# Other whole-kernel instruction orders for a recommender tower, with 19 native pairs for 26

### What does this kernel compute?

```python
e = jnp.stack([tbl_f[ids[:, f]] for f in range(32)], axis=1)      # 1024 x 32 fields x 16
def cin(x, Ws, bs):                                               # three layers, 128 outputs each
    x0 = h = x
    xs = []
    for i in range(3):
        z = (x0[:, :, None, :] * h[:, None, :, :]).reshape(B, F * G, E)
        y = relu(einsum('oc,bce->boe', Ws[i], z) + bs[i][None, :, None])
        if i != 2:
            half = y.shape[1] // 2
            x_keep, h = y[:, :half, :], y[:, half:, :]
        else:
            x_keep, h = y, y
        xs.append(x_keep)
    return sum(concatenate(xs, axis=1), axis=2)                   # 1024 x 256
h = concatenate([cin(e, [W0, W1, W2], [b0, b1, b2]), dense_ctx], axis=1)   # 1024 x 272
h = maximum(h @ W_top1 + b_top1, 0.0)                             # 512
h = maximum(h @ W_top2 + b_top2, 0.0)                             # 256
y = h @ W_top3
```

### What was edited?

The four lists that give each engine its order are replaced. Counted in the lists: native pairs 26 to 19 (wide ones 14 to 9, narrow ones 12 to 10), split pairs 54 to 61, low parts on VectorE 15 to 22 (wide 10 to 13, narrow 5 to 9), low parts on GpSimd 39 in both (wide 24 to 26, narrow 15 to 13). Products, layer-0 work, relus, sums and gathers are the same in number; their places differ. Nothing else in the kernel is edited: which pairs have split and which native weights (0 to 6, and 2, 4, 7) comes out the same.

```diff
--- before.py
+++ after.py
@@ -51,38 +51,38 @@
 
 
 DVE_ORDER = """
-sA xA qA aA lA bA sB w1 xB z1A2 z1A3 qB z1A0 z1A1 lB z1A4 d1A0 z1A5 aB z1A6 sC z1A7 d1A6 bB xC w2 z2A3 z2A4
-z2A2 z2A7 qC z2A6 z2A0 aC lC z2A5 bC z2A1 z1B0 z1B3 z1B1 d1B0 z1B5 z1B6 z1B2 z1B4 sD z1B7 xD z1C2 z1C3 sE qD
-lD z1C0 z1C1 aD z1C4 z1C5 z2B0 z2B2 d1C5 z1C6 bD z1C7 z2B4 xE d1C4 z2B5 z2B1 d2B4 z2B6 z2C1 qE d2B6 z2B3
-d2C1 z2C0 lE z2B7 z2C6 aE z2C4 z1D2 z1D3 bE d2C6 z1D1 z1D0 z2C5 z2C2 z1D4 z1D5 z2C7 z2C3 z1D6 z1D7 d1D6 z1E2
-z1E3 z1E1 z1E0 z1E5 z1E4 z2D0 z2D5 z1E7 z2D2 d1E5 z1E6 z2D3 z2D6 z2D1 z2D7 d2D1 z2E5 d2D6 z2E4 z2E7 z2E0
-z2E3 z2D4 z2E6 z2E2 z2E1 d2E6 d2E1
+sA xA qA aA lA bA w1 sB xB z1A2 z1A3 z1A0 z1A1 qB z1A4 z1A5 lB d1A5 z1A6 z1A7 aB w2 sC bB xC z2A3 z2A6 z2A4
+z2A7 z2A2 z2A0 z2A5 d2A6 qC z2A1 z1B1 aC lC z1B0 bC z1B3 d1B0 z1B2 z1B6 z1B5 d1B3 z1B4 z1C2 d1B5 z1C3 z1C0
+z1C1 sD d1C3 xD z1C4 z1C5 qD sE z1B7 z1C7 z1C6 aD lD z2B0 z2B2 xE z2B1 z2B4 bD z2B5 z2B6 z2C1 z2B3 d2B2 d2B1
+qE z2C0 lE aE z2C6 z2B7 bE z1D2 z1D1 d1D2 z1D4 z1D3 z1D0 d2C6 z1D6 z1D5 z2C5 z2C7 z1D7 z2C2 d2C5 d1D5 z2C3
+z2C4 z2D5 z2D0 z2D2 d2D5 z1E2 z1E3 d2C2 z1E1 z1E5 d1E2 z2D3 z1E7 z1E0 z1E4 z2D6 z1E6 d1E0 d2D3 d1E6 z2D1
+z2D7 z2E5 z2E4 z2E7 z2E0 z2E3 d2E5 z2E2 z2D4 z2E6 d2E0 z2E1 d2E6 d2E1
 """.split()
 
 
 PE_ORDER = """
-eA fA gA uA vA tA eB N1A2 H1A3 fB H1A0 H1A1 L1A3 tB N1A4 L1A0 H1A5 gB L1A1 uB N1A7 L1A6 H1A6 L1A5 vB eC N2A4
-N2A2 H2A3 fC N2A7 H2A6 H2A0 gC tC uC vC L2A0 L2A3 H2A5 H2A1 L2A6 L2A1 H1B0 L2A5 L1B0 H1B1 H1B3 H1B5 H1B6
-N1B4 H1B2 L1B5 L1B3 eD N1C2 L1B2 fD N1B7 L1B1 tD H1C3 L1B6 H1C0 gD uD H1C4 L1C0 H1C5 H2B0 L1C5 H2B2 L1C3
-H1C1 L1C1 vD N1C7 L1C4 L1C6 L2B0 H1C6 eE H2B5 L2B2 L2B4 H2B4 L2B5 H2B6 fE H2B1 L2B6 H2C1 H2B3 L2B1 L2C1 tE
-H2C0 N2B7 uE H2C6 gE L2B3 L2C0 N2C4 N1D2 L2C6 H1D3 H1D1 vE L1D3 H1D0 L1D1 N2C2 N1D4 H1D5 N2C7 H1D6 H2C3 L1D5
-L2C5 L1D0 H2C5 L2C3 L1D6 N1D7 H1E3 H1E1 L1E3 H1E0 N1E2 N1E4 H1E5 L1E1 H2D0 N1E7 L1E0 N2D2 L2D0 H1E6 H2D5
-L2D5 H2D3 L1E6 H2D6 L1E5 N2D7 L2D3 L2D1 H2D1 H2E5 L2D6 N2E4 L2E5 N2E7 H2E0 H2E3 top N2D4 L2E3 N2E2 L2E0 L2E6
-H2E1 H2E6 L2E1
+eA fA gA uA vA tA eB H1A2 H1A3 H1A0 L1A2 N1A4 H1A5 fB L1A5 L1A1 L1A0 N1A7 H1A6 H1A1 gB L1A6 tB uB L1A3 vB eC
+H2A3 N2A4 N2A7 L2A3 N2A2 H2A6 H2A0 H2A5 fC L2A0 L2A6 H2A1 L2A5 H1B1 gC uC tC vC L2A1 H1B0 L1B0 H1B3 L1B1
+H1B2 H1B6 L1B3 H1B5 L1B2 H1B4 N1C2 L1B5 L1B6 H1C3 L1B4 H1C0 H1C1 L1C3 L1C0 eD N1C4 L1C1 fD H1C5 N1B7 L1C5
+N1C7 gD uD tD H2B0 H1C6 H2B2 L1C6 H2B1 H2B4 L2B0 vD L2B4 eE H2B5 H2B6 L2B2 L2B1 fE H2B3 H2C1 H2C0 uE tE gE
+L2B3 N2B7 L2C1 L2B6 L2C0 L2B5 vE H2C6 H1D2 L1D2 H1D1 H1D4 H1D3 L1D1 L2C6 H1D0 L1D4 H1D6 H1D5 L1D0 N2C7 H2C5
+L1D6 N1D7 L1D3 L1D5 H2C2 L2C5 N2C4 H2C3 L2C3 L2C2 H1E2 L2D5 L2D2 L2D0 H1E3 N1E4 N1E7 L1E3 L1E2 H2D5 H2D0
+H1E0 H2D2 L1E0 H2D3 H1E5 H1E1 H1E6 L2D3 L1E6 H2D6 L1E1 L1E5 N2D7 L2D6 H2E5 top N2E7 N2E4 L2D1 L2E5 H2E3 N2E2
+L2E3 H2E0 H2D1 H2D4 L2E0 H2E6 H2E1 L2D4 L2E6 L2E1
 """.split()
 
 
 ACT_ORDER = """
-xA cA tA w1 xB r0A cB h1A3 tB h1A0 h1A1 h1A5 h1A6 w2 xC r1A r0B cC h2A3 tC h2A6 h2A0 h2A5 h2A1 h1B0 r0C r2A
-h1B1 h1B3 h1B5 h1B6 h1B2 xD cD tD h1C3 h1C0 h1C1 r1B h1C4 h1C5 h2B0 h2B2 xE h1C6 r0D h2B4 h2B5 r1C cE h2B6
-h2B1 tE h2C1 h2B3 h2C0 h2C6 r2B h1D3 h1D1 h1D0 h2C5 r0E h1D5 h2C3 h1D6 h1E3 r2C h1E1 h1E0 r1D h1E5 h2D0 h2D5
-h1E6 h2D3 h2D6 h2D1 r1E h2E5 h2E0 h2E3 h2E6 r2D h2E1 r2E
+xA cA tA w1 r0A xB h1A2 h1A3 cB h1A0 h1A1 tB h1A5 h1A6 w2 xC r1A h2A3 r0B cC h2A6 h2A0 h2A5 tC h2A1 h1B1
+h1B0 h1B3 r2A r0C h1B2 h1B6 h1B5 h1B4 h1C3 h1C0 h1C1 xD cD h1C5 tD r1B h1C6 xE h2B0 h2B2 h2B1 h2B4 r1C h2B5
+h2B6 r0D cE h2B3 h2C1 tE h2C0 h2C6 r2B h1D2 r0E h1D1 h1D4 h1D3 h1D0 h1D6 h1D5 h2C5 h2C2 r1D h2C3 h2D5 h2D0
+h2D2 h1E3 h1E2 r2C h1E0 h2D3 h1E5 h1E1 h1E6 h2D6 r1E h2D1 h2E5 h2E0 h2E3 h2D4 h2E6 h2E1 r2D r2E
 """.split()
 
 POOL_ORDER = """
-gA1 gB1 gA3 gB7 gC2 gD1 gC5 l1A3 gC1 gD1 l1A1 l1A5 gD1 gE2 gD2 S1A gD1 l2A3 l2A6 l2A0 gD1 l2A5 l2A1 gE1 gD1
-gE1 S2A l1B3 l1B5 l1B2 l1B1 l1B6 l1C3 l1C0 S1B l1C1 l2B0 l1C6 l2B2 l2B5 S1C l2B1 l2B3 l2C0 S2B l1D3 l1D1
-l1D0 l2C5 l1D5 l2C3 l1E3 S2C l1E1 l1E0 l2D0 l2D5 l1E6 l2D3 S1D l2E5 S1E l2E0 l2E3 S2D
+gA3 gB2 gA1 gB3 gC1 gB3 gD1 gC6 l1A2 l1A1 gD1 l1A0 gC1 l1A6 l1A3 gE1 gD1 gE2 l2A3 gD2 l2A0 l2A5 l2A1 gD1 S1A
+gD2 l1B1 S2A l1B2 l1B6 l1B4 gE1 l1C0 l1C1 l1C5 S1B l1C6 l2B0 l2B4 S1C l2B6 l2B3 l2C1 l2C0 l2B5 S2B l1D1 l1D4
+l1D0 l1D6 l1D3 S1D l2C3 l2D2 l2D0 l1E3 S2C l1E5 l1E1 l2D6 S1E l2D1 l2E3 l2D4 S2D
 """.split()
 Z_RING, S_RING, Y_BANKS = 8, 5, 3
```

### Where does the old version spend its time?

One profiled execution on the slowest core, in us unless ns is written; L12 is line 12 of the kernel. 1 busy time (PEld: TensorE's weight loads), 2 busy tenths in 40 slices (PEclk: granted clock), 3 DMA queues, 4 the chain that ended last, 5 costly groups with the idle time before them and its releaser, 6 DMA issues.

```text
span 185.9 us, 1823 instructions; the slowest of 8 cores (172.4 to 185.9 us)
## 1 busy us (share of the span) xinstructions
PE 143.5 (77%) x577; PEld 99.4 (53%) x577; DVE 131.2 (71%) x135; ACT 81.3 (44%) x112; POOL 133.9 (72%) x112
## 2 busy tenths in 40 slices
PE   0047220697689989469999799599999989999975
PEld 0045110593567656225776477265756676778564
DVE  0143500870998992898898999999799589999032
ACT  2133100832382694117673795225842483842131
POOL 3877871398278789970999999917997489997040
PEclk9999555579999999969999999999999999999699
DMA  2747689569998389991000001999918991000000
GB/s 50 187 84 218 141 213 233 178 128 197 212 212 182 70 213 211 213 203 22 4 0 0 0 0 46 191 214 212 210 41 184 215 247 41 4 0 0 0 0 0
DMA packets 15882, 22.19 MB, mean 119 GB/s; under 512 B 2305, under 2 KB 8594, under 8 KB 15874
## 3 DMA queue, kind: packets, MB, share of 16 engines
q1 hardware_dynamic: 14850, 21.83, 53.8%
q0 software_dynamic: 1024, 0.26, 1.8%
HBM read 21.82 MB, written 0.26 MB: 119 GB/s over the span
## 4 chain that ended last, share of the span: by engine, by line
PE 33%; DMA 27%; issue 12%; DVE 11%; another core or an unknown queue 6%; SPq 5%; POOL 3%; ACT 2%; DVEq 0%; ACTq 0%
PE y L730 25%; DMA gathered<-in_table,rows 10%; DMA xrep_b<-x_dram 9%; DVE z_ring L554 7%; DMA xrep_a<-x_dram 4%; SPq L338 3%; DMA xrep_b<-in_w_split 3%; POOL zlo L400 3%; PE y L701 2%; DVE zlo L562 2%; PE picked L679 1%; PE picked L682 1%; ACT zhi L440 1%; DVE rounded L584 1%
## 5 line engine op out<-in xcount | busy, mean ns | idle before, releaser
L400 POOL TENSOR_TENSOR zlo<-z_ring,zhi 128x1024 fp32r<-128x1024 f32 (+1 forms) x39 | 80.2, 2080 | 18.9 <-ACT zhi L440 18.3
L440 ACT ACTIVATE zhi<-z_ring 128x1024 fp32r<-128x1024 f32 (+1 forms) x54 | 47.6, 898 | 39.8 <-DVE z_ring L554 34.8
L730 PE MATMUL y<-z_ring,w_nat 128*128 128x512 f32 (+1 forms) x104 | 42.5, 539 | 13.1 <-DVE z_ring L554 13.0
L554 DVE TENSOR_TENSOR z_ring<-xrep_a,h 128x512 f32<-128x512 f32 (+1 forms) x48 | 39.6, 857 | 13.1 <-ACT h L494 9.5
L730 PE MATMUL y<-zhi,w_hi 128*128 128x512 f32 (+1 forms) x108 | 40.8, 387 | 1.7 <-ACT zhi L440 1.7
L392 POOL DMA_INDIRECT gathered<-in_table,rows x32 | 34.1, 1064 | 8.0 <-issue 7.2
L554 DVE TENSOR_TENSOR z_ring<-xrep_b,h 128x1024 f32<-128x1024 f32 x32 | 37.6, 1214 | 2.1 <-DMA xrep_b<-x_dram 1.3
L730 PE MATMUL y<-zhi,w_lo 128*128 128x512 f32 (+1 forms) x108 | 37.6, 358 | 0.0
L730 PEld LDWEIGHTS y<-z_ring,w_nat 128*128 128x128 f32 x104 | 20.3, 205 | 27.2 <-issue 20.7
L730 PE MATMUL y<-zlo,w_hi 128*128 128x512 f32 (+1 forms) x108 | 32.3, 400 | 1.7 <-DVE zlo L562 1.7
L562 DVE TENSOR_TENSOR zlo<-z_ring,zhi 128x1024 fp32r<-128x1024 f32 (+1 forms) x15 | 25.3, 1684 | 6.1 <-ACT zhi L440 6.0
(11 more groups left out here) (74 smaller groups left out, 92.8 us busy)
## 6 DMA issues: line engine op xcount, KB each, us to landing
xrep_b<-x_dram SPq DMA_DIRECT2D x16, 512.0 KB, 17.4
xrep_a<-x_dram SPq DMA_DIRECT2D x16, 256.0 KB
xrep_a<-x_dram SPq DMA_DIRECT2D x8, 512.0 KB
xrep_b<-in_w_split SPq DMA_DIRECT2D x1, 896.0 KB
xrep_a<-in_w_split SPq DMA_DIRECT2D x1, 896.0 KB, 10.5
w_nat<-in_w_native SPq DMA_DIRECT2D x2, 384.0 KB, 9.1
gathered<-in_table,rows POOLq DMA_INDIRECT x32, 8.6
early<-in_top_w SPq DMA_DIRECT2D x1, 512.0 KB, 9.0
```

What stands on the lines that cost most here:

```text
L400: nc.gpsimd.tensor_tensor(lo_of(step, i), z_pair_of(step, i), hi_of(step, i).bitcast(F32), ALU.subtract).then_inc(lo_pool_ready, 1)
L440: return nc.scalar.activation(to, src, ACT.Copy)
L554: nc.vector.tensor_tensor(z_pair_of(step, i).rearrange("p (t n) -> p t n", t=2), xrep[c % 2][:, 2 * i:2 * i + 2, 0:WIDTH[c]], h[c][:, None ...
L730: op = nc.tensor.matmul(y_of(step), w, z[:, k * width:(k + 1) * width], start=(start and t == 0), stop=(PE_LAST[step] == item and t == len ...
```

### How long did it take before?

| | us |
|---|---|
| median of 3 runs (lowest, highest) | 187.69 (187.4, 188.08) |
| the profiled execution, its own time | 187.93 |
| its span, core 5, the slowest | 185.9 |
| spans of all cores, 0 to 7 | 183.6, 180.5, 185.6, 181.1, 177.3, 185.9, 172.4, 182.0 |
| granted TensorE clock, median of cores 0 to 3 | 0.838 |
| granted TensorE clock, median of cores 4 to 7 | 0.938 |

### Did it help?

Slower: a run takes 9.5% more time than it did.

| | kernel before | kernel after |
|---|---|---|
| median of 10 runs, us | 187.49 (184.29 to 190.45) | 204.85 (201.74 to 207.38) |
| ratio, 95% interval | | 1.0952 (1.0887 to 1.1018) |
| span of the profiled core, us | 185.9 (core 5) | 203.0 (core 7) |

A forecast was written before the change was run, and what follows sets the result against it. TensorE was taken to bound the lower-clock cores' second half, VectorE core 5. Core 5: -4 + 1 + 10 - about 8 = -1 us; core 0: -3 us, 1 to 2 staying; forecast 186.6 us, range 183.5 to 190.2.

The forecast's parts named there:

- +10, about 8 us that idle time swallows: VectorE on core 5: seven added low parts cost 10 us together, of which idle time absorbs about 8.
- -3 us on the lower clock: TensorE, second half, lower-clock cores: seven pairs turned split save about 3 us; 1 to 2 stay on core 0.
- -4 + 1 us: Core 5 gathers: products of 1C fill VectorE's 3.97 us wait at D's spread; C's later last gather loses about 1.
- The strongest way to the other side: VectorE has no gap from 100 us; half the added 10 us reaches core 5's end: 190 us; chance of slower 0.37.

The follow-up runs named there:

- the seven thin ones: Kernel after, lists and waits unchanged, seven low parts on VectorE (three wide, four narrow) computed on 8 columns only: 204.58 us, 15.4 from the kernel before.

### Why was the prediction wrong?

It forecast 186.6 us, 183.5 to 190.2, and a small gain; the change took 204.85 us for 187.49.

**The main cause.** The new lists behind the end of step 2B (groups D and E, and what is left of 2C) cost nearly all of it. With the old lists up to there and the new ones behind, the kernel took 205.01 us; with the new ones up to there and the old ones behind, 189.69 us, beside 185.28 us for the kernel before on the same chip. In the profiles that stretch grew from 61 us (core 5) to 75 us (core 7), VectorE's busy time in it from 45.1 to 54.5 us, TensorE's idle time from 4.4 to 15.5 us.

**What in those lists costs.** Two parts, neither of them all. (1) VectorE's added low parts: with all fourteen of that stretch cut to 8 columns the kernel took 199.03 us, 5.8 us less than the kernel after (3.6 if each is measured from the kernel before on its own chip). That took about as much VectorE time out of the stretch, 9 us, as the change had put in, so in the new order the added time is worth some 4 to 6 us. In the old order seven more pairs split, with as many low parts on VectorE as the new kernel has, cost 9.6 us, of which two new waits of VectorE for TensorE (5.09 and 4.05 us) may be a part. (2) The rest, 13.8 us above the kernel before, stays with VectorE no busier than before (45.3 for 45.1 us in the stretch). It goes with waits between engines: in the kernel after ScalarE waits 4.96 us for a low part and 7.67 us for TensorE, both for the oldest slot of a five-slot ring. That these waits are the cause is not shown. With two of the low parts and four high products moved to where their slot is freed earlier, the kernel took 201.72 us, 3 us less; moving one low part alone removed a 6.4 us wait of VectorE and gained nothing beyond the scatter of the runs. With seven of the newly split pairs native again it took 199.83 us, still 12.4 us above the kernel before, with VectorE still busy 138.4 us. So none of the words tried alone carries the loss, and the order as a whole does; how it divides between waits for slots, for low parts and for products, and the lower clock, is not settled. A ring with more slots was not tried.

**The step that failed: "+10, about 8 us that idle time swallows".** The prediction let 8 of the 10 us of new low parts vanish in idle time of VectorE. The 10 were right: VectorE's busy time rose by 9.8 us. No row gives the 8; the prediction's own figures gave VectorE on core 5 only 0.3 us of idle time from 100 to 130 us and 4 from 130 to 165. The prediction put five of the seven added low parts in the last stretch; behind 2B there are seven more than before, 14 for 7. And in that stretch VectorE and TensorE had little room before: on core 5 TensorE was busy 56.65 of 61 us, and VectorE's timeline from 125 to 171 us had four gaps, 4 us together:

```profile
133.95 2.35 DVE L554 TENSOR_TENSOR z_ring<-xrep_b,h 128x1024 f32<-128x1024 f32 x2 [1.27 <-DMA xrep_b<-x_dram]
...
144.67 1.28 DVE L554 TENSOR_TENSOR z_ring<-xrep_a,h 128x512 f32<-128x512 f32 x2 [0.49 <-DMA xrep_a<-x_dram]
147.07 1.28 DVE L554 TENSOR_TENSOR z_ring<-xrep_a,h 128x512 f32<-128x512 f32 x2 [1.11 <-DMA xrep_a<-x_dram]
149.53 1.29 DVE L554 TENSOR_TENSOR z_ring<-xrep_a,h 128x512 f32<-128x512 f32 x2 [1.17 <-DMA xrep_a<-x_dram]
```

Idle time of VectorE at the very end, behind its last product, can swallow nothing. In the kernel after, VectorE runs without a gap from 132.5 to 168 us on core 7, while TensorE waits 2.06 and 3.24 us for low parts. The stretch did not take in 8 of 10 us, it grew by 14, and for the new waits between engines the prediction had no term.

**The step on TensorE, "-3 us on the lower clock".** Six split passes were to take less time than four native ones, 1.59 us for 2.10. The 2.10 us came from a row of layer 0 (L701), but a native pair costs the same there: two of them, one after the other, took 4.37 us on core 0.

```profile
115.90 4.37 PE L730 MATMUL y<-z_ring,w_nat 128*128 128x512 f32 x8
```

The gain did not come. TensorE's busy time went from 143.5 to 144.8 us. In the last stretch it was 59.5 us for 56.7, at a mean granted clock of 0.91 for 0.97; times the clock both are near 55 us (an estimate from these four figures), so the lower clock accounts for the difference. Behind the first of the two waits it was 0.50. Cores 0 to 3, on which the gain was expected, took 188.7 to 194.4 us for 180.5 to 185.6, though their clock was higher than in the profile before (0.92 to 0.94 for 0.83 to 0.85). Split pairs trade TensorE's time for a chain over three engines, and here TensorE waited more for that chain (11 us more idle time in the last stretch) than it could win.

**The step on the early stretch, "-4 + 1 us".** The prediction had 4 us gained where VectorE waited for the gathered rows of group D, and 1 us lost at those of C. VectorE's 3.97 us wait at the spread of D is indeed not in the new trace. But the time was not won: the spread of C started at 51.4 us for 46.6, later by 4.8 us where 3 to 4 were forecast, and that of D at 85.7 us for 75.0. A part of this is the order on ScalarE: the relu of step 0A, which waits for the load of the bias, now stands ahead of the rounding of group B. VectorE waits 11.61 us for that rounding where it waited 9.54 us for the relu before, and its next products start 2 us later than before. The kernel before on core 5, then the kernel after on core 7:

```profile
33.23 1.29 DVE L554 TENSOR_TENSOR z_ring<-xrep_a,h 128x512 f32<-128x512 f32 x2 [9.54 <-ACT h L494]
...
34.57 0.69 DVE L584 TENSOR_TENSOR rounded<-early,rounded 128x512 fp32r<-128x512 f32 x1 [11.61 <-ACT rounded L440]
```

At the end of 2B the kernel after was 2 to 3 us behind, not 3 us ahead.

**The strongest way to the other side** named the right direction and a part of the mechanism, low parts that land on a VectorE without gaps, but priced it at 190 us. It let half of the 10 us through, as an engine's added work and nothing else. What it lacks is the new order's waits between engines: with VectorE's time in the stretch back at its old value, 13.8 us of loss stayed.

### What carries over to other kernels?

When a change reorders everything, cut both traces at the same event of the work, not at the same time, and join the old lists to the new at that event: two such runs told here where the loss is, which single edits could not. Before counting idle time as room for added work, look in the stretch where the work lands and ask what still follows it; room behind an engine's last product is none. In a ring, look for the oldest slot's holder in every engine's list, but do not price the wait that you see there as a gain: removing 6.4 us of it gained nothing beyond the scatter of the runs.

### What did the runs show of the hardware?

VectorE and GpSimd hold each other up on these subtractions, and a short instruction can last as long as a wide one. With low parts of 8 columns VectorE's instruction lasted 0.17 us while GpSimd was idle, and up to 2.23 us while GpSimd made low parts. VectorE's products beside the same GpSimd instructions kept their 1.21 us each, two in 2.35 us; they take `h` from PSUM and so have one input in SBUF, where a low part has two (first fence: VectorE, second: GpSimd; the run with fourteen thin ones, core 7):

```profile
137.87 2.23 DVE L563 TENSOR_TENSOR zlo<-z_ring,zhi 128x8 fp32r<-128x8 f32 x1
...
142.47 2.35 DVE L554 TENSOR_TENSOR z_ring<-xrep_a,h 128x1024 f32<-128x1024 f32 x2
...
155.89 1.70 DVE L563 TENSOR_TENSOR zlo<-z_ring,zhi 128x8 fp32r<-128x8 f32 x1
...
170.93 0.17 DVE L563 TENSOR_TENSOR zlo<-z_ring,zhi 128x8 fp32r<-128x8 f32 x1 [4.05 <-ACT zhi L440]
```

```profile
135.34 4.74 POOL L400 TENSOR_TENSOR zlo<-z_ring,zhi 128x1024 fp32r<-128x1024 f32 x2 [1.41 <-ACT zhi L440]
141.35 7.12 POOL L400 TENSOR_TENSOR zlo<-z_ring,zhi 128x1024 fp32r<-128x1024 f32 x3 [1.27 <-ACT zhi L440]
...
155.20 8.25 POOL L400 TENSOR_TENSOR zlo<-z_ring,zhi 128x1024 fp32r<-128x1024 f32 x4
```

It goes both ways: four low parts that took GpSimd 8.25 us here took it 10.64 us in the kernel after, where VectorE's are full width:

```profile
153.83 10.64 POOL L400 TENSOR_TENSOR zlo<-z_ring,zhi 128x1024 fp32r<-128x1024 f32 x4
```

The Trainium skill, SBUF — State Buffer, section "SBUF: two separate sides", says that the port pair shared by the two engines is an exclusive lock held for the whole instruction, also against a VectorE operation with two SBUF inputs while GpSimd reads SBUF. The trace agrees, with 0.17 us against 2.23 us for the same 8 columns, and with the products, which have one SBUF input, not held up. So a low part on VectorE is priced by what GpSimd does beside it (a wide one 1.22 us alone, 2.09 us in the mean of the kernel after), and thinning it takes off less than its length: the seven thin ones took 4 us off VectorE, not 8 to 10, and the fourteen thin ones still took 10.5 us together.
